# A sparse-graph layer with a mixture of experts: expert numbers held in registers in the last tiles, four row buffers for one more pair of gathers, and the first two row tiles interleaved

**Trace summary.** One profiled execution on the slowest core, in us unless ns is written; L12 is line 12 of the kernel. 1 busy time (PEld: TensorE's weight loads), 2 busy tenths in 40 slices (PEclk: granted clock), 3 DMA queues, 4 the chain that ended last, 5 costly groups with the idle time before them and its releaser, 6 DMA issues.

```text
span 951.6 us, 24513 instructions
## 1 busy us (share of the span) xinstructions
PE 887.0 (93%) x8304; PEld 782.8 (82%) x8305; DVE 725.6 (76%) x1571; ACT 618.4 (65%) x843; POOL 293.6 (31%) x225
## 2 busy tenths in 40 slices
PE   0689999999999999999997899999999999999985
PEld 0378888888888888888885788898888898888764
DVE  5889999999999999999997675765555555555443
ACT  4899999999999999999981433344333443334331
POOL 1000000404004050040504563555544555544421
PEclk9899999999999999999998999999999999999999
DMA  9636567786787868878655963332322233322211
GB/s 337 252 111 217 197 229 224 191 288 196 219 308 180 298 193 268 275 179 284 183 162 206 280 199 41 58 50 44 55 50 44 44 47 52 55 39 38 43 30 23
DMA packets 62264, 147.25 MB, mean 155 GB/s; under 512 B 13792, under 2 KB 39776, under 8 KB 52352
## 3 DMA queue, kind: packets, MB, share of 16 engines
q1 hardware_dynamic: 46448, 127.53, 42.2%
q0 software_dynamic: 15760, 19.02, 12.4%
HBM read 115.33 MB, written 31.19 MB: 154 GB/s over the span
## 4 chain that ended last, share of the span: by engine, by line
PE 75%; DVE 12%; issue 4%; ACT 4%; DMA 3%; POOL 1%; SPq 1%; POOLq 0%; ACTq 0%; DVEq 0%
PE PS L1280 10%; PE PS L1250 9%; PE PS L1262 9%; PE PS L1269 9%; PE PS L1388 6%; PE PS L1424 6%; PE PS L1426 6%; PE PS L1425 6%; PE PS L1390 6%; PE PS L1389 5%; DVE W L841 2%; DVE W L861 1%; PE PS L1405 1%; DVE W L867 1%; DMA W<-adj_u 1%
## 5 line engine op out<-in xcount | busy, mean ns | idle before, releaser
L736 ACT ACTIVATE R<-PS,b 128x256 f32<-128x256 f32 (+1 forms) x320 | 126.5, 446 | 251.0 <-PE PS L1390 244.6
L562 POOL DMA_INDIRECT out<-stage,dest x71 | 124.4, 1752 | 177.8 <-DVE stage L1139 93.0
L527 POOL DMA_INDIRECT table<-entry,slots x64 | 91.0, 1422 | 270.3 <-DVE slots L965 253.2
L1388 PE MATMUL PS<-R,W 128*128 128x256 f16 (+1 forms) x640 | 167.0, 262 | 6.3 <-issue 5.1
L1390 PE MATMUL PS<-R,W 128*128 128x256 f16 (+1 forms) x640 | 167.0, 262 | 0.0
L1389 PE MATMUL PS<-R,W 128*128 128x256 f16 (+1 forms) x640 | 166.0, 261 | 0.0
L1424 PE MATMUL PS<-W,R 128*128 x568 | 155.0, 273 | 5.8 <-DVE R L1111 5.0
L1426 PE MATMUL PS<-W,R 128*128 x568 | 154.9, 273 | 0.0
L1425 PE MATMUL PS<-W,R 128*128 x568 | 154.9, 273 | 0.0
L841 DVE SCALAR_TENSOR_TENSOR W<-W 128x2048 f16<-128x2048 f32 x64 | 145.7, 2283 | 4.5 <-ACT W L629 4.2
L618 ACT ACTIVATE W<-W 128x2048 bf16<-128x2048 f32 x64 | 121.7, 1902 | 13.2 <-DMA W<-adj_u 13.2
(11 more groups left out here) (199 smaller groups left out, 1225.1 us busy)
## 6 DMA issues: line engine op xcount, KB each, us to landing
W<-adj_u SPq DMA_DIRECT2D x64, 1024.0 KB, 7.9
stage<-w_all SPq DMA_DIRECT2D x32, 512.0 KB, 5.1
W<-w_split SPq DMA_DIRECT2D x12, 1024.0 KB, 12.6
w_split<-stage_h SPq DMA_DIRECT2D x24, 256.0 KB, 3.2
w_split<-stage_l SPq DMA_DIRECT2D x24, 256.0 KB, 3.4
W<-x SPq DMA_DIRECT2D x4, 1024.0 KB, 11.0
x1t<-x SPq DMA_DIRECT2D x16, 256.0 KB, 2.9
xn_rows<-xnt_hl SPq DMA_DIRECT2D x16, 256.0 KB
```

Source lines behind the costliest of these rows:

```text
L736: ins = act.activation(h32[:, f * n:(f + 1) * n], h1[q][:, (f % 2) * n:(f % 2 + 1) * n], ACT.Relu, scale=H_UP / (W_UP * CUR_UP), bias=b1[: ...
L1388: pe.matmul(o, w1h, x_high, start=(c == 0), stop=False)
```

**Old kernel.**

- median of 3 runs: 954.92 us (953.99 to 955.45)
- profiled execution: 953.83 us, span 951.6 us
- PE, DVE, ACT, POOL busy: 93%, 76%, 65%, 31% of the span
- mean granted TensorE clock: 0.991
- DMA: 147.25 MB, mean 155 GB/s

**Task.**

```python
def gnn(cur, adj):                       # adj: 4096 x 4096, mostly zero, cur: 4096 x 256
    head = (adj > 0).astype(float32)
    head = head / maximum(sqrt(sum(head * head, -1)), 1e-12)
    inc = adj + head
    return (inc @ cur) / sum(inc, -1)

def ffn(x):                              # 8 experts, 2 for each of 4096 rows, 256 -> 1024 -> 256
    probs = softmax(x @ router_w.T)
    weights, experts = top_k(probs, 2); weights /= sum(weights)
    h = relu(x @ w1[e].T + b1[e]);  y = h @ w2[e].T + b2[e]
    return sum of weights * y over the row's two experts

x = x + gnn(layernorm(x), adj)
x = x + ffn(layernorm(x))
```

**Change tried.** Start: the first two row tiles of adj are interleaved on PE (`first_tiles`), DVE makes the mask of tile 0 from adj in one operation (`first_mask`), the normalizations and high parts come in another order on ACT and DVE, the loads of x come further ahead of those of adj, and the weight chunks begin at tile 2. Passage: the last tile of adj has its token lists ahead of, and its small steps behind, the u operands; the row turns of tiles 0 and 1 come within and right behind the last u pass, and their halves go to `first_xs` in the stage buffer instead of the region R that the pass reads. Gathers of tiles 6 and 7 use row buffers 2 and 3 and stand ahead of the scatters of tiles 2 and 3. End: for the tiles of 128 rows each expert number is loaded once, in the middle of an earlier `second`, and the waits for weights stand once ahead of them.

The diff, cut to its core:

```diff
         xg = [a[:, b, :].rearrange("p (s d) -> p s d", s=SUB) for a in (stage_h, stage_l) for b in range(2)]
+        first_xs = [stage[:, 1, (1 - b) * CH // 2:(2 - b) * CH // 2].bitcast(F16) for b in range(2)]
...
             j = 2 * m + b
-            return j if isinstance(j, int) and j < 4 else b
+            return j % 4 if isinstance(j, int) and j < 8 else b
...
+        def highs_until(t, h):
+
+            return 2 * h + t + 1 if isinstance(t, int) and t < 2 else 2 * t + h + 1
+
         def chunks_of(t):
 
-            return [t] if t < 4 else [4, 5] if t == 4 else [t + 1] if t < NT - 1 else []
+            first = ([], [], [0], [1], [2], [3, 4], [5], [6, 7], [8], [9, 10], [11, 12])
+            return first[t] if t < len(first) else [t + 2] if t < NT - 2 else []
...
                              x_v[:, g * LNT:(g + 1) * LNT, :]).then_inc(x_all_in[g], 16)
-                if g > 0:
-                    load_unit(g - 1)
+                if g > 1:
+                    load_unit(g - 2)
+            load_unit(2)
             load_unit(3)
             sp.dma_start(rw[:, :, :], rw_t).then_inc(small_in, 16)
             sp.dma_start(b1[:, :], b1_t).then_inc(small_in, 16)
@@ -446,6 +453,8 @@
 
             for t in range(NT):
                 for h in range(2):
+                    if t == 1:
+                        sp.wait_ge(positive_ready, h + 1)
                     if t < NT - 2:
                         sp.wait_ge(low_ready, 2 * t + h + 1)
                         load_unit(2 * t + h + 4)
@@ -455,17 +464,17 @@
                     if p + 2 < NPAIR:
                         sp.wait_ge(rows_out, 32 * (p + 1))
                         load_x(p + 2)
+                if t == NT - 2:
+                    sp.wait_ge(tiles_ready, 2)
+                    sp.wait_ge(table_put, 16 * (8 * EQ + 1))
+                    for j in range(EARLY):
+                        load_list(j // 2, j % 2)
                 for c in chunks_of(t):
                     sp.wait_ge(wlow_ready, c + 1)
                     if c >= HE * NCH:
                         store_split(c)
                     if c + 2 < NT:
                         load_w(c + 2)
-                if t == NT - 2:
-                    sp.wait_ge(tiles_ready, 2)
-                    sp.wait_ge(table_put, 16 * (8 * EQ + 1))
-                    for j in range(EARLY):
-                        load_list(j // 2, j % 2)
             for b in range(2):
                 sp.wait_ge(w_in[b], W_LOADED * (b + 1))
...
-                elif isinstance(j, int) and j < 6:
+                elif isinstance(j, int) and j < 8:
                     waits_apart(pool, (tok_ready, j + 1), (xt_ready, j - 3))
...
             put(0, 0)
             scatter(EQ + 1)
             put(0, 1)
-            step(3)
+            gather(3, 0)
+            gather(3, 1)
+            put(1, 0)
+            put(1, 1)
...
             act.preload_act_table_set("natural_log_exp_and_others")
-            positive(0, 0)
-            make_mask(0, 0)
+            x_root(0)
             make_high(0, 0)
-            x_root(0)
-            norm(0)
+            norm(1)
             cur_high(0)
             cur_high(1)
-            positive(0, 1)
-            make_mask(0, 1)
+            make_high(1, 0)
+            x_root(1)
             make_high(0, 1)
-            x_root(1)
-            norm(2)
+            norm(3)
             cur_high(2)
             cur_high(3)
-            for t in range(NT):
-                if t > 0:
+            make_high(1, 1)
+            positive(1, 0)
+            make_mask(1, 0)
+            positive(1, 1)
+            count_root(0)
+            make_mask(1, 1)
+            copy_spread(0)
+            scale_mask_sums(0)
+            positive(2, 0)
+            count_root(1)
+            copy_spread(1)
+            make_mask(2, 0)
+            positive(2, 1)
+            make_mask(2, 1)
+            scale_mask_sums(1)
+            make_high(2, 0)
+            make_high(2, 1)
+            for t in range(2, NT):
+                if t > 2:
                     make_high(t, 0)
                     make_high(t, 1)
...
                 wait(act, h1_ready, 4 * (j - 1))
+                if isinstance(j, int) and j < 2:
+                    act.wait_ge(wlow_ready, E * NCH)
                 n = 2 * DC * rows_of(j)
-                act.activation(xs[b][:, 0:n], (early_xT if isinstance(j, int) and j < EARLY else xT[b])[:, 0:n],
+                act.activation(row_halves(m, b)[:, 0:n], (early_xT if isinstance(j, int) and j < EARLY else xT[b])[:, 0:n],
                                ACT.Copy).then_inc(xs_ready, 1)
 
...
             act.wait_ge(tiles_ready, 2)
             x_parts(0, 0)
+            x_parts(0, 1)
             var_root(NPAIR - 1)
             hidden(0, 0)
             rows_high(NPAIR - 1)
             copy_turned(NPAIR - 1)
-            x_parts(0, 1)
             hidden(0, 1)
...
-                dve.wait_ge(high_ready, n + 1)
+                dve.wait_ge(high_ready, highs_until(t, h))
                 wait(dve, low_done, t - 1)
-                if t < 2:
+                if n == 3:
                     dve.wait_ge(table_put, 16)
                 dve.scalar_tensor_tensor(low[t % 2][h], adj_sb[:, n % 4, :], ADJ_UP, high[t % 2][h], ALU.mult,
                                          ALU.subtract).then_inc(low_ready, 1)
...
+            def first_mask(h):
+
+                dve.wait_ge(adj_in[h], 16)
+                dve.tensor_scalar(mu[0][h], adj_sb[:, h, :], 0.0, None, ALU.is_gt).then_inc(mask_ready, 1)
...
             group_stats(0)
             group_stats(1)
+            group_vars(0)
+            group_stats(2, slice(0, 2))
             group_scales(0)
-            norm(1)
+            norm(0)
+            first_mask(0)
+            group_stats(2, slice(2, LNT))
+            group_stats(3)
+            group_vars(1)
+            group_scales(1)
             make_low(0, 0)
-            group_stats(2)
-            group_stats(3)
-            group_scales(1)
-            norm(3)
+            norm(2)
+            first_mask(1)
             make_low(0, 1)
-            for g in range(LNG):
-                cur_low(g)
-            for t in range(NT):
-                if t > 0:
-                    make_low(t, 0)
+            cur_low(0)
+            cur_low(1)
+            make_low(1, 0)
+            cur_low(2)
+            cur_low(3)
+            counts(0)
+            make_low(1, 1)
+            head_scale(0)
+            for h in range(2):
+                add_mask(0, h)
+            counts(1)
+            for h in range(2):
+                add_high(0, h)
+            head_scale(1)
+            for h in range(2):
+                add_mask(1, h)
+            for h in range(2):
+                add_high(1, h)
+            residual(0)
+            for t in range(2, NT - 1):
+                make_low(t, 0)
                 counts(t)
-                if t > 0:
-                    make_low(t, 1)
-                if t == NT - 1:
-                    for j in range(4):
-                        tokens(j // 2, j % 2)
+                make_low(t, 1)
                 if t % 2 and t >= 3:
                     rows_low((t - 3) // 2)
                 if t % 4 == 2 and t >= 6:
...
-                    residual(t - 1)
+                residual(t - 1)
...
@@ -1192,6 +1246,19 @@
                     weight_low(c)
                 if t == NT - 3:
                     early_tiles()
+            for j in range(4):
+                tokens(j // 2, j % 2)
+            make_low(NT - 1, 0)
+            counts(NT - 1)
+            make_low(NT - 1, 1)
+            head_scale(NT - 1)
+            for h in range(2):
+                add_mask(NT - 1, h)
+            for h in range(2):
+                add_high(NT - 1, h)
+            residual(NT - 2)
+            rows_low(NPAIR - 2)
+            second_choice(NQ - 2)
             residual(NT - 1)
             variances(NPAIR - 1)
             list_places(NQ - 2)
...
             late_tiles()
             outputs(0, 1)
             h_parts(1, 1)
+            tokens(3, 0)
+            tokens(3, 1)
             outputs(1, 0)
             h_parts(2, 0)
             outputs(1, 1)
-            tokens(3, 0)
             h_parts(2, 1)
             outputs(2, 0)
-            tokens(3, 1)
             single_tiles()
             with dve.Fori(3, PAIR_LAST - 1) as m:
...
-            warm(12)
...
-            def u_pass(q, r):
+            def u_pass(q, r, between=None):
                 t, o = 4 * q + r, acc[r % 2][:, 0:D]
                 for h in range(2):
+                    if h == 1 and between:
+                        between()
                     wait(pe, u_ready, 2 * t + h + 1)
                     for jj in range(UJ):
...
-                if first and r == 0:
-                    for h in range(2):
-                        pe.wait_ge(ch_ready, 2 * h + 2)
-                        mask_pass(0, 0, h)
-                        high_pass(0, 0, h)
```

(119 more changed lines are left out.)

**Predicted.** The prediction took TensorE, busy 359.11 of 360 us, to bound nearly the whole run. Its terms, 7.5 + 5.5 + 2.5 + 1.5 + 5 = 22 us saved, gave 933 us, range 925 to 943.

**Effect.** Change in run time: -1.6%.

The changed kernel takes 939.58 us (median of 4 runs, 938.64 to 940.87) against 955.18 us beside it: a ratio of 0.984, 95% interval 0.983 to 0.986, so 15.6 us or 1.6% less.

A forecast was written before the change was run, and what follows sets the result against it.

The forecast's parts named there:

- the term of the end: Tiles of 128 rows: one expert-number load per tile, within second, removes 5 of 7.9 us of waits ahead of second and hidden.
- start: First row tiles, interleaved: about 190 instead of 125 TensorE matmuls done by 55 us, counted as 7.5 us.
- the wait ahead of the last u pass: Passage: token lists, residual and routing steps on VectorE move behind, so 5.5 of TensorE's 6.3 us wait go.
- the first two tiles: Passage: halves of tiles 0 and 1 ready behind the u pass, removing 2.5 us of gap and wait.
- the gathers moved up: Passage: earlier gathers take away TensorE's 1.5 us wait.
- The fear: Strongest other way: VectorE and ScalarE cannot follow an earlier TensorE, head start becomes waits; about 958 us; slower given 0.03.
- late lists holding VectorE: Part of the strongest other way, beside loads within second costing 0.5 us each; about 958 us in all; slower given 0.03.

**Why the prediction held, and which steps of it did not.**

The kernel became 15.6 us faster; 22 us were forecast, with a range that holds the time. The sum came out smaller because one term had the wrong sign, and not still smaller because the term of the end was too small. Read from the traces at the same work in both, the five terms came to 5.9 (start, 7.5 forecast), 7.1 (the wait ahead of the last u pass, 5.5), 3.6 (the first two tiles, 2.5), minus 12.2 (the gathers moved up, plus 1.5) and 9.1 us (the last tiles, 5): 13.5 us in all, the difference of the two spans. So it is in part luck that the range held: one term missed by 13.7 us, and the other four together came out 5.2 us above their forecast.

*The main cause.* TensorE gets to the seventh tile of the second stage (tile 6, from 0) far earlier through the start and the end of the first stage (16.6 us by tile 5 in the traces), and the last tiles run faster (8.9 us, with that part changed alone: 946.48 against 955.38 us). Against this stands one new wait of TensorE, 13.0 us in one execution of the changed kernel and 9.9 in another. With the token copies and gathers of tiles 6 and 7 put back where they were, the kernel took 928.0 us: that move alone costs some 10 to 12 us of what the rest wins.

*Start: 7.5 us forecast.* The kernel with the old start turned its first rows 7.2 us later than one that differed from it in the start and the last tiles only; in the changed kernel itself 5.9 us were left in the steady part. At tile 6 it was still 6.2 us behind, with waits of 8.4 and 8.0 us. About 2 us were lost on the way in the changed kernel: at about 195 us ScalarE twice waited 1.5 us for a chunk of weights. SyncE stood behind a store of rows that took 12.6 us, just where two chunks fall into one row tile, and TensorE's wait for a scale there was 2.2 and 2.8 us in two executions of the changed kernel against 0.8 us in three variants with the same start. The mechanism was right.

*The wait ahead of the last u pass: 5.5 us forecast.* All 6.3 us went, and 0.5 us ahead of a scale with them. The fear that VectorE and ScalarE, busy 344 and 339 of 360 us, could not follow did not come true: no u operand was late.

*The first two tiles: 2.5 us forecast.* From the last u pass to the hidden layer of the second tile the lead grew by 3.6 us.

*The gathers moved up: 1.5 us forecast, and this is the step that failed.* It took the gather's wait of 1.5 us as removed because the gather stands earlier in the program, and did not ask when the list that it reads can be there. That list hangs on the table stores of the last routed rows, and these on the DMA engines. Before, the weight loads were through by then, and the lists could be asked for 6.2 us after the last store; in the changed kernel the same loads were still under way, and it took 15.0 us. Placed ahead of the outputs of tile 2, the token copies then held VectorE for 19.3 us, and with it the bank that TensorE's next product needed. With 4 of the 12 MB of weights moved behind the lists, and VectorE's order left as changed, the lists could be asked for after 5.8 us, the wait fell to 2.4 us and the time to 929.8 us (the last stores of rows, 0.5 MB behind those loads in SyncE's program, came earlier with it; their share is not separated). So two things make the wait together: an order that puts a blocking read ahead of work that frees TensorE, and a store that lands late behind bulk loads. The forecast had named "late lists holding VectorE" only as a part of the way in which it would end slower, at no price of its own.

This agrees with the Trainium skill ("Trainium Kernel Development and Optimization", section Key Constraints), which says that DMAs issued from the SP, ACT and POOL queues run on the same 16 engines and interleave: stores issued by GpSimd landed late while loads issued by SyncE ran (15.0 us against 5.8 with less of them ahead). The Trainium skill's page "DMA: Bandwidth & Descriptors", section Queues, rings and completion order, adds that each engine takes turns between queues packet by packet. The trace of the changed kernel fits this: from 538 to 548 us, with table stores and weight loads both under way, it counts 441 packets of the straight transfers' queue and 460 of the indexed ones'; the order in which one engine took them, no run here shows.

*The clock.* Behind the 13 us in which TensorE stood, its granted clock was 0.50 from 570 to 574 us, the 1.2 GHz level; 18 matmuls ran in these 4 us, where 88 had taken 9.0 us at full clock (548 to 557 us). From tile 5's turn to tile 6's the changed kernel took 26.05 us, before 11.83: 14.2 us more, that is the 13.0 of the wait and some 2 us of the clock, less a short gather wait of before.

*The last tiles: 5 us forecast, 8.9 measured.* The mechanism was right in that the time was not VectorE's, which the wait of 5.0 us was put down to: with only the loads of the expert number and the waits for weights moved, 8.9 us went. How much of it is the register load and how much the waits for weights that stood beside it ahead of `hidden`, no run separates. The size was not right, and the reason lies in how the idle column is counted. Two gaps of the trace before, then the places that answer to them in the changed kernel (start, modelled length, line, idle):

```profile
890.55 0.27 PE L1426 MATMUL PS<-W,R 128*128 x1
891.34 0.23 PE L1388 MATMUL PS<-R,W 128*128 128x128 f16 x1 [0.52 <-issue]
...
887.13 0.38 PE L1405 MATMUL PS<-ident,stage_h 128*128 128x128 f16 x4
888.03 0.28 PE L1424 MATMUL PS<-W,R 128*128 x1 [0.52 <-DVE R L1111]
```

```profile
884.22 0.27 PE L1514 MATMUL PS<-W,R 128*128 x1
884.33 0.22 PE L1473 MATMUL PS<-R,W 128*128 128x128 f16 x1
...
888.40 0.38 PE L1490 MATMUL PS<-ident,stage_h 128*128 128x128 f16 x4
888.63 0.28 PE L1512 MATMUL PS<-W,R 128*128 x1
...
882.51 0.27 PE L1514 MATMUL PS<-W,R 128*128 x1
882.96 0.28 PE L1512 MATMUL PS<-W,R 128*128 x1 [0.17 <-issue]
```

Idle time is counted from the modelled end of a matmul, 0.27 us after its start, but in a full pipeline the next one starts after 0.11 us. So the gap that shows 0.52 us is worth 0.79 less 0.11, 0.68 us; the one ahead of the second product is 0.90 us from the turns' start to the next matmul against 0.23 after the change, 0.67 us. The load that is left, in the middle of a second product, costs 0.45 less 0.11, 0.34 us. Two gaps gone and one new: 1.0 us a tile over nine tiles, where 8.9 us were measured.

*What stays open.* What start and last tiles are worth in the changed kernel can't be had by taking them out of it: with the old start it took 940.8 us, with the old last tiles 942.2, only 1.2 and 2.6 us more than its 939.6 (2.9 and 4.3 more than its second median, 937.9). These variants had waits of 8.4 and 8.0 us, the changed kernel 13.0 and 9.9. The stores let the lists go after 11.1 to 11.4 us in three variants with the same loads ahead of them, and after 13.2 and 15.0 us in two executions of the changed kernel. This lag follows the weight loads: in all five traces the lists could be asked for within 1.7 us of the landing of the last load (557.5, 558.5 and 564.7 us in the variants, 562.0 and 565.4 us in the changed kernel). Why the loads took longer in the changed kernel, no run shows; in its first trace they, with all else, came at 376 GB/s from 536 to 548 us and at 149 GB/s from 548 to 560 us, with the DMA engines busy in both stretches.

**What to carry to other kernels.**

Before a wait is moved up in an in-order engine's program, find the last event that it hangs on, and what that engine would have done meanwhile: here copies that read a list stood in front of the work that frees TensorE's bank, and cost 10 us. A faster stage brings its successors into the time of transfers that used to be over, so small stores on the critical path should be issued and landed ahead of bulk loads that nobody needs yet. For short gaps between pipelined matmuls take start to start, less the start to start in a full pipeline, and not the idle column.

**What the runs showed of the hardware.**

Small indexed stores let their reader go 5.8 to 7.5 us after the last one's instruction ended, where the 1 MB loads of another queue had landed (three kernels), and after 11.1 to 15.0 us while such loads ran, within 1.7 us of the landing of the last of them; that and the change of this lag between executions of one program (13.2 and 15.0 us) were not expected. A register load in TensorE's stream cost 0.34 us here within a run of full-rate matmuls of 256 columns, and about 0.67 us, with the waits that stood beside it, between two products.
